# Eight dense experts moved from behind the routed batches to between them, on one Trainium2 core

**Profiler page.** The page is one execution under the profiler, slowest core; times in us unless marked ns, Lnnn a source line. Parts: engine busy times, 40 slices in busy tenths (PEclk is TensorE's granted clock), DMA queues, the critical chain, the costliest instruction groups (busy, mean ns, idle before and its releaser), DMA issues.

```text
span 937.0 us, 9215 instructions
## 1 busy us (share of the span) xinstructions
PE 883.0 (94%) x2770; PEld 451.9 (48%) x2770; DVE 657.9 (70%) x1218; ACT 643.9 (69%) x848; POOL 152.2 (16%) x167
## 2 busy tenths in 40 slices
PE   5999999989979999999999999999999997789987
PEld 5633333437667444444444444444444443278832
DVE  6533343353388888979899997999999999544235
ACT  2365554541299988877978887797898797269832
POOL 0000000000001000000000810000175041337750
PEclk9999999999989999999999999999999999989999
DMA  8986667503039999789645334202433300377623
GB/s 299 302 284 233 245 217 275 204 2 110 10 93 245 191 205 226 151 187 220 89 104 179 118 107 179 91 16 86 179 116 121 112 16 20 93 218 226 193 95 144
DMA packets 105102, 145.29 MB, mean 155 GB/s; under 512 B 11709, under 2 KB 51447, under 8 KB 104919
## 3 DMA queue, kind: packets, MB, share of 16 engines
q1 hardware_dynamic: 101782, 137.90, 51.8%
q0 software_dynamic: 3264, 6.74, 2.1%
HBM read 122.02 MB, written 22.60 MB: 154 GB/s over the span
## 4 chain that ended last, share of the span: by engine, by line
PE 67%; DVE 13%; ACT 6%; issue 5%; SPq 4%; DMA 4%; POOL 1%; DVEq 0%; ACTq 0%; POOLq 0%
PE psum L2236 32%; PE psum L1982 14%; DVE big L1488 6%; PE psum L2066 4%; ACT work L930 3%; DMA big<-adj_cols_dram 2%; PE psum L2094 2%; DVE work L1478 2%; PE psum L2090 2%; PE psum L2089 2%; PE psum L2302 2%; DMA y_dram<-big,rows 1%; ACT work L946 1%; PE psum L2321 1%; SPq L530 1%
## 5 line engine op out<-in xcount | busy, mean ns | idle before, releaser
L2236 PE MATMUL psum<-big,h 128*128 128x512 f32 (+1 forms) x1092 | 453.0, 567 | 16.9 <-DVE big L1488 16.9
L1488 DVE TENSOR_TENSOR big<-work,big 128x1536 f32<-128x1536 f32 (+1 forms) x182 | 298.6, 1641 | 46.2 <-PE psum L2236 38.6
L2236 PEld LDWEIGHTS psum<-big,h 128*128 128x128 f32 x1092 | 205.2, 191 | 247.3 <-issue 194.2
L946 ACT ACTIVATE work<-work,shift 128x1536 f32<-128x1536 f32 (+1 forms) x182 | 268.6, 1476 | 19.8 <-DVE work L1478 19.6
L930 ACT ACTIVATE work<-rows,h 128x512 f32<-128x512 f32 x234 | 158.9, 712 | 1.1 <-DVE big L1488 0.8
L1982 PE MATMUL psum<-big,h 128*128 128x512 f32 x312 | 145.3, 608 | 0.0
L719 POOL TENSOR_SCALAR_AFFINE_SELECT big<-big 128x128 f32<-128x128 f32 x50 | 22.4, 448 | 523.8 <-DMA big<-adj_cols_dram 521.4
L1478 DVE TENSOR_SCALAR work<-rows,h 128x512 f32<-128x512 f32 x234 | 106.3, 482 | 0.2
L1982 PEld LDWEIGHTS psum<-big,h 128*128 128x128 f32 x312 | 56.3, 191 | 68.8 <-issue 68.4
L743 POOL DMA_INDIRECT sorted_dram<-rows x44 | 71.3, 1621 | 102.0 <-ACT rows L1013 63.2
L806 ACT ACTIVATE work<-big 128x2048 bf16<-128x2048 f32 (+1 forms) x42 | 74.9, 1784 | 12.4 <-POOLq L732 9.8
(11 more groups left out here) (292 smaller groups left out, 874.0 us busy)
## 6 DMA issues: line engine op xcount, KB each, us to landing
big<-adj_cols_dram SPq DMA_DIRECT2D x30, 2048.0 KB, 7.9
sorted_dram<-zeros SPq DMA_DIRECT2D x15, 910.0 KB, 19.9
big<-adj_cols_dram SPq DMA_DIRECT2D x9, 1024.0 KB, 7.2
big<-adj_cols_dram SPq DMA_DIRECT2D x6, 1536.0 KB, 6.6
rows<-stats_dram SPq DMA_DIRECT2D x12, 768.0 KB, 11.6
h_t<-experts_dram SPq DMA_DIRECT2D x17, 257.5 KB
rows<-sorted_dram SPq DMA_DIRECT2D x29, 130.0 KB
h<-experts_dram SPq DMA_DIRECT2D x12, 257.5 KB
```

Source lines behind the costliest of these rows:

```text
L946: nc.scalar.activation(place, place, ACT.Exp, bias=shift[:, 0:1], scale=-1.0).then_inc(g_e, 1)
L1488: nc.vector.tensor_tensor(wadj[:, n % 2, :, 0:w], wexp[:, n % SLOTS, :, 0:w], ring[:, place:place + 1, 0:w].broadcast_to([128, HEADS, w]), ...
L2236: done = nc.tensor.matmul(sums[i], h[:, t, 0:H], wadj[:, t % 2 if v == "plain" else 0, i, 0:w], start=t == 0, stop=t == TILES - 1)
```

**Old kernel.**

| what | value |
| --- | --- |
| time, median of 3 | 941.46 us (940.66 to 941.91) |
| the profiled execution's own time | 938.71 us |
| its span | 937.0 us |
| TensorE clock granted, mean | 0.989 |
| TensorE busy in the span | 883.0 us (94%) |
| VectorE / ScalarE / GpSimd busy | 657.9 / 643.9 / 152.2 us |
| scatters to y_dram on GpSimd (L766) | 58, 56.3 us busy, mean 970 ns |
| start of the last scatter | 906.75 us |
| start of the last addition of a y piece (L1887) | 932.00 us, 1.22 us long |
| DMA, 910.3 to 918.3 us (three slices of 2.675 us) | 335, 398, 326 GB/s |
| last batch's results written (L1854, start) | 898.90 us |

**Reference program.**

```python
logits = jnp.einsum('bsd,de->bse', xn, Wr) + br
top_vals, top_idx = jax.lax.top_k(logits, K)          # K = 2, E = 8
w = jax.nn.softmax(top_vals, axis=-1)
w_full = jnp.einsum('bsk,bske->bse', w, jax.nn.one_hot(top_idx, E, dtype=w.dtype))
for e in range(E):
    h = jax.nn.gelu(jnp.einsum('bsd,dh->bsh', xn, W1[e]) + b1[e], approximate=False)
    y_e = jnp.einsum('bsh,hd->bsd', h, W2[e]) + b2[e]
    y = y + y_e * w_full[..., e, None]
...
return x + y
```

**Change tried.** Each dense expert e is made in batch step 13 + 2e on TensorE, with its Gelu on ScalarE and its scaling on VectorE one step later. Expert e's down product follows in the step of expert e + 1, and that of the last one comes behind the batches. For the banks this takes, the batches' hidden product goes from two banks to one (bank 1), the dense hidden pair uses banks 6 and 7, and the spread gates use bank 2 alone. The routing of the last chunk is brought forward (its steps' numbers, and 10 small VectorE operations a step in the place of 6). The additions of the y pieces no longer stand between the dense scalings on VectorE.

```diff
--- before.py
+++ after.py
@@ -490,8 +490,9 @@
                 return first_main[:, t0:t1, NP // 4 - w:NP // 4]
             return first_tail[:, t0 - MAIN:t1 - MAIN, NP // 4 - w:NP // 4]
 
-        NODES_KEPT_AT, NORMED_AT, WEIGHED_AT, GATED_AT, LAST_TURNED_AT, GATES_TURNED_AT = 2, 8, 11, 13, 11, 19
-        SET_STEPS, LAST_STEPS, TAIL_STEPS = 6, 7, 6
+        NODES_KEPT_AT, NORMED_AT, WEIGHED_AT, GATED_AT, LAST_TURNED_AT, GATES_TURNED_AT, DENSE_AT = 2, 6, 7, 8, 8, 11, 13
+        DENSE_STEPS = range(DENSE_AT, DENSE_AT + 2 * E, 2)
+        SET_STEPS, LAST_STEPS, TAIL_STEPS = 6, 7, 10
 
         turned_in, down_in, back_in = (bank[b][:, 0:BATCH] for b in (0, 3, 4))
 
@@ -1078,7 +1079,7 @@
                     act.wait_ge(m_down, e - 1)
                 for a in range(HALVES):
                     at = HID + HALVES * H + a
-                    last = nc.scalar.activation(act_of(e)[:, a, :], bank[2 * (e % 2) + a][:, 0:CHUNK], ACT.Gelu,
+                    last = nc.scalar.activation(act_of(e)[:, a, :], bank[6 + a][:, 0:CHUNK], ACT.Gelu,
                                                 bias=expert_of(e)[:, at:at + 1])
                 last.then_inc(m_act, 1)
 
@@ -1108,7 +1109,7 @@
                 if n >= 3:
                     act.wait_ge(b_down, n - 2)
                 for a in range(HALVES):
-                    last = nc.scalar.activation(act_h[:, n % 3, a, :], bank[1 + n % 2][:, a * BATCH:(a + 1) * BATCH], ACT.Gelu,
+                    last = nc.scalar.activation(act_h[:, n % 3, a, :], bank[1][:, a * BATCH:(a + 1) * BATCH], ACT.Gelu,
                                                 bias=b1_of(n, a))
                 last.then_inc(b_act, 1)
 
@@ -1136,9 +1137,9 @@
                     last_turned()
                 if n == GATES_TURNED_AT + 1:
                     gates_turned()
-
-            for e in range(E):
-                last_gelu(e)
+                if n - 1 in DENSE_STEPS:
+                    last_gelu(DENSE_STEPS.index(n - 1))
+
             act.wait_ge(m_down, E)
             nc.scalar.activation(last_feat, bank[5][:, 0:CHUNK], ACT.Copy).then_inc(m_input, 1)
 
@@ -1855,9 +1856,19 @@
                                                    batch[:, n % NX, k, H + 1:ROW], None, ALU.mult)
                 last.then_inc(b_y, 1)
 
+            def last_scaled(e):
+
+                dve.wait_ge(m_act, e + 1)
+                dve.wait_ge(m_spread, e + 1)
+                nc.vector.tensor_tensor(act_of(e), act_of(e),
+                                        bank[2][:, 0:CHUNK].unsqueeze(1).broadcast_to([128, HALVES, CHUNK]),
+                                        ALU.mult).then_inc(m_scaled, 1)
+
             for n in range(BATCHES):
                 batch_where(n)
                 batch_y(n)
+                if n - 1 in DENSE_STEPS:
+                    last_scaled(DENSE_STEPS.index(n - 1))
                 if n == NODES_KEPT_AT:
                     nodes_kept(last_chunk, bank[5])
                     statistics(order, last_chunk)
@@ -1871,14 +1882,6 @@
             for _ in routing:
                 pass
 
-            def last_scaled(e):
-
-                dve.wait_ge(m_act, e + 1)
-                dve.wait_ge(m_spread, e + 1)
-                nc.vector.tensor_tensor(act_of(e), act_of(e),
-                                        bank[4 + 2 * (e % 2)][:, 0:CHUNK].unsqueeze(1).broadcast_to([128, HALVES, CHUNK]),
-                                        ALU.mult).then_inc(m_scaled, 1)
-
             def results_added(q):
 
                 t0, t1 = PIECES[q]
@@ -1889,12 +1892,7 @@
                         order.done(last)
                 last.then_inc(c_out, 1)
 
-            for e in range(E - 2):
-                last_scaled(e)
-            results_added(0)
-            for e in range(E - 2, E):
-                last_scaled(e)
-            for q in range(1, len(PIECES)):
+            for q in range(len(PIECES)):
                 results_added(q)
             dve.wait_ge(m_turned, Y_SIDE)
             of_last = x_kept[:, SORTED:TILES, :]
@@ -2296,12 +2294,28 @@
 
             def last_hidden(e):
 
-                if e >= 2:
-                    pe.wait_ge(m_act, e - 1)
+                if e >= 1:
+                    pe.wait_ge(m_act, e)
                 for a in range(HALVES):
-                    last = nc.tensor.matmul(bank[2 * (e % 2) + a][:, 0:CHUNK], expert_of(e)[:, a * 128:(a + 1) * 128],
+                    last = nc.tensor.matmul(bank[6 + a][:, 0:CHUNK], expert_of(e)[:, a * 128:(a + 1) * 128],
                                             last_feat, start=True, stop=True)
                 last.then_inc(m_hid, 1)
+
+            def last_spread(e):
+
+                if e >= 1:
+                    pe.wait_ge(m_scaled, e)
+                nc.tensor.matmul(bank[2][:, 0:CHUNK], pick[:, e, :], last_bf[0:PARTED, :], start=True,
+                                 stop=True).then_inc(m_spread, 1)
+
+            def last_down(e):
+
+                pe.wait_ge(m_scaled, e + 1)
+                for a in range(HALVES):
+                    at = HID + a * H
+                    last = nc.tensor.matmul(bank[5][:, 0:CHUNK], expert_of(e)[:, at:at + H], act_of(e)[:, a, :],
+                                            start=False, stop=e == E - 1 and a == HALVES - 1)
+                last.then_inc(m_down, 1)
 
             def batch_turned(n):
 
@@ -2315,10 +2329,10 @@
             def batch_hidden(n):
 
                 pe.wait_ge(b_input, n + 1)
-                if n >= 2:
-                    pe.wait_ge(b_act, n - 1)
+                if n >= 1:
+                    pe.wait_ge(b_act, n)
                 for a in range(HALVES):
-                    last = nc.tensor.matmul(bank[1 + n % 2][:, a * BATCH:(a + 1) * BATCH], w1_of(n, a), turned[:, n % 3, :],
+                    last = nc.tensor.matmul(bank[1][:, a * BATCH:(a + 1) * BATCH], w1_of(n, a), turned[:, n % 3, :],
                                             start=True, stop=True)
                 last.then_inc(b_hid, 1)
 
@@ -2362,37 +2376,18 @@
                     turn_last()
                 if n == GATES_TURNED_AT:
                     turn_gates()
-
-            def last_spread(e):
-
-                if e >= 2:
-                    pe.wait_ge(m_scaled, e - 1)
-                nc.tensor.matmul(bank[4 + 2 * (e % 2)][:, 0:CHUNK], pick[:, e, :], last_bf[0:PARTED, :], start=True,
-                                 stop=True).then_inc(m_spread, 1)
-
-            def last_down(e):
-
-                pe.wait_ge(m_scaled, e + 1)
-                for a in range(HALVES):
-                    at = HID + a * H
-                    last = nc.tensor.matmul(bank[5][:, 0:CHUNK], expert_of(e)[:, at:at + H], act_of(e)[:, a, :],
-                                            start=False, stop=e == E - 1 and a == HALVES - 1)
-                last.then_inc(m_down, 1)
-
-            pe.wait_ge(m_in, 48)
-            pe.wait_ge(m_input, GATE_SIDE)
-            last_hidden(0)
-            last_hidden(1)
-            pe.wait_ge(b_y, BATCHES)
-            last_spread(0)
-            last_spread(1)
-            nc.tensor.matmul(bank[5][:, 0:CHUNK], b2_rows[0:PARTED, :], last_gates[0:PARTED, :], start=True, stop=False)
-            for e in range(E):
-                if e + 2 < E:
-                    last_hidden(e + 2)
-                last_down(e)
-                if e + 2 < E:
-                    last_spread(e + 2)
+                if n == DENSE_AT:
+                    pe.wait_ge(m_in, 48)
+                    pe.wait_ge(m_input, GATE_SIDE)
+                    nc.tensor.matmul(bank[5][:, 0:CHUNK], b2_rows[0:PARTED, :], last_gates[0:PARTED, :], start=True, stop=False)
+                if n in DENSE_STEPS:
+                    e = DENSE_STEPS.index(n)
+                    if e > 0:
+                        last_down(e - 1)
+                    last_hidden(e)
+                    last_spread(e)
+
+            last_down(E - 1)
             pe.wait_ge(m_input, Y_SIDE)
             for k in range(TILES - SORTED):
                 last = nc.tensor.transpose(bank[7][:, 128 * k:128 * (k + 1)], last_feat[:, 128 * k:128 * (k + 1)], ident[:, :])
```

**Estimate beforehand.** TensorE was taken to bound most of the stretch, and the chain behind the last batch to be exposed: span 942.5 against 937.0, or 5.5 us longer, plus 2 us for stalls, giving 949 us, range 944.5 to 955.

**Effect.** Slower: a run takes 1.8% more time than it did.

With the change the kernel takes 957.31 us (956.59 to 958.77, 8 runs), against 940.28 us before (8 runs): a ratio of 1.0185, interval 1.0171 to 1.0198, or 17 us slower. The forecast was slower too, but 949 us with a range to 955, so the size was wrong. The span of the profiled execution grew from 937.0 to 953.3 us.

What follows compares the result with a forecast made beforehand.

Steps and rivals of the forecast that it cites:

- its gaps: TensorE idle in the last twelve batches, behind GpSimd's slower scatters: a few us; filled, TensorE's end comes some 4 us earlier.
- The stretch from batch 13 to batch 28: TensorE between these batches' back products: 29.3 us of batch work and 30.7 us of dense work.
- the term of 2 us for all stalls: 2 us added for stalls from the single hidden bank and ten routing operations a step on VectorE.
- The start of the dense work: On TensorE after batch 13's back product, ending at 862.5 us, with the gates' transposes, 0.4 us, moved ahead.
- The tail: After batch 28's back product: results 0.6, scatters and landing 3.5, loads 9.3, additions 2.4, store and end 3.8 us.
- The way to the other side: Interleaved TensorE work needs less than the gaps assumed, piece loads land in 6 us: about 939 us; faster: 0.06.

**Why the direction was right and the size wrong.**

**The main cause.** The dense experts were cover for the chain behind the last batch, and the change took them from over it. After the last routed batch come its scatters, their landing, the loads of y_dram, the additions and the store; from the issue of the loads alone this takes 16.8 us in the changed kernel. In the kernel before, 32 us of dense work ran on TensorE beside this chain and the backlog of scatters. With the dense experts left out of it altogether, that kernel took 927.1 us in place of 940.5, so they cost only 13.4 us there. With the dense experts put back behind the batches, on their old banks, and the single hidden bank and the earlier, denser routing kept, the kernel took 941.2 us, against 957.3 with the whole change. With four of the eight put back it took 944.8.

**The second cause.** Among the batches each expert made TensorE wait. ScalarE and VectorE took the expert's Gelu and scaling one step late, behind the next batch's, so TensorE waited for the scaled product 6.5 us in eight waits, the longest, 1.9 us, only behind the last batch. With both moved into the expert's own step the kernel took 952.6 us, 4.8 less.

Point by point:

- That TensorE bounds the stretch and the change removes no work was right: TensorE was busy 884.1 us after and 883.0 before.
- That the chain behind the last batch would be exposed, and that this would outweigh what TensorE gains, was right. The forecast took the span to lose 5.5 us net before stalls. With both mends (Gelu in its own step, and two hidden banks for the first 14 batches) the loss was still 1.09%, 10 us.
- That TensorE would fill its gaps and end some 4 us earlier was wrong. Between batch 13 and batch 28 it idled 4.0 us before and 5.0 after: the waits for scatters went, and the waits for the scaled product came in their place. Its last work, the dense result turned back, started 936.18 - 829.95 = 106.2 us after the last chunk's nodes were turned, against 931.16 - 830.21 = 101.0 before, so 5 us later. Only with both mends was it earlier, by 1.7 us (99.3).
- The stretch from batch 13 to batch 28 was mis-sized. It was put at 60.0 us of TensorE work (29.3 for batches, 30.7 for experts) and took 67.1. The work was counted right: with Gelu and scaling in their own step the stretch took 60.8. What failed was the term of 2 us for all stalls. It looked at the single hidden bank and the routing, and not at the expert's own path over Gelu (1.27 us) and scaling (1.22 us) to its down product. Standing behind the next batch's work, this path ended 2.96 us after that batch's down product, while TensorE had 2.39 us of other work.
- The start of the dense work was put at 862.9 us and was 864.5. These 1.6 us, for the single bank and the crowded routing, nearly used up the 2 us by themselves. The single bank accounts for 0.6 of them: with two banks for the first 14 batches, batch 13 came 0.64 us earlier. The rest fits the crowded routing, which was not tried by itself.
- The tail was a little short: 4.1 us from the last back product to the loads, measured 4.9; 15.5 us from there to the end, measured 16.8, since the loads took 10.6 us and not 9.3. Together 2.1 us.
- The sum over the terms: 1.6 + 7.1 + 0.8 + 1.3 = 10.8 us above the forecast span of 942.5, and the span was 953.3. The 2 us for stalls cover part of that, so the forecast was 8.8 us short in the span: it had 7.5 us of growth, and 16.3 came.
- The way to the other side (the dense tail's removal wins, 939 us) did not come: even with less waiting on TensorE, in the kernel with both mends, it was still at 949.8.

The Trainium skill, Perfetto Trace Analysis, section Optimization Strategy (under Identifying Performance Opportunities), says of kernels whose most contended engine changes over time that performance may be improved by interleaving those regimes. Here the interleaving of the GpSimd-paced batches with the dense experts took away TensorE's waits for the scatters and made the kernel 1.85% slower, since the work that it moved had a second use as cover; the measurement decides.

**What to carry to other kernels.**

Independent work behind a pipeline is not idle weight if a chain of transfers runs beside it. Before it is moved forward, leave it out once: the time that this saves (here 13.4 of 32 us) is what it costs where it stands. Ahead of the chain's start it costs its length less the idle time that it really fills there: over the kernel without them, the eight experts cost 30.2 us as the change placed them and 22.7 us with both mends. If it is moved, put each helper engine's part right behind the product it waits for, and check that the way round over the other engines is shorter than what the first engine has to do meanwhile. In an in-order engine also look at what a long wait stands in front of: one addition that waited for a load held back a scaling and, with it, 2.7 us of TensorE.

**What the runs showed of the hardware.**

The row of a scatter on GpSimd does not end when its data has landed. In the changed kernel the last one starts at 934.26 us and is 0.97 us long, but the loads that wait for it start at 936.52, 2.26 us after its start. In the kernel without dense experts it is the same: 907.18 and 909.44. The Trainium skill, Perfetto Trace Analysis, section DMA Instruction — SWDGE (GPSIMD), says that the profiler's end of such an instruction is when its descriptors are generated and not when the data is moved; the trace agrees, with 1.3 us between the row's end and the loads.

GpSimd's rate of two scatters in 2.54 us, not TensorE's 2.17 us a batch, sets the end of the batches whenever they run unmixed. It hid 1.3 us of a loss of 2.2 us on TensorE in the kernel with all experts put back, and took 3.9 us of the gain in the one with four put back, where it made the way from the last back product to the loads 9.2 us long and not 5.4.
